# A decoder block: self scores two heads at a time, the last tile by halves, split first weights, and products of ones in PE's gaps

## What was changed

Self scores are computed for two units at a time: the products of the two alternate, each on its own 32 rows of the array and in its own bank. The last half of the last tile's experts (`f_down` of tile 3, expert 1) and the last norm are done for 128 tokens at a time, with statistics of their own; the normalising step moves from ScalarE, which used a scale and a bias that GpSimd prepared, to one VectorE instruction, and each half has a store of its own. The first weights (`qk`) come in two transfers, and the products for the queries wait for the first alone. At 24 places in PE's list, eight of them ahead of its first real step, PE does two 128x512 products of ones into `bank_out`, whose result nobody reads. The ones are written first of all on VectorE, and PE waits for them instead of for the last of the early constants. All times in `LOADS` and `PLAN` are new, so the order of steps changes in many places on every engine; among them, the first softmax's exponential now stands ahead of the load of `aout` on ScalarE.

```diff
--- before.py
+++ after.py
-    (("x", 0), 0.300, 3.343, "dve", 4.031),
-    (("qk", 0), 0.780, 5.622, "pool", 6.757),
-    (("aout", 0), 15.180, 20.789, "pool", 24.808),
+    (("x", 0), 0.300, 3.343, "dve", 4.019),
+    (("qk", 0), 0.780, 4.483, "pool", 6.397),
+    (("aout", 0), 15.660, 22.615, "pool", 23.800),
...
+FIRST_DOWNS, STORES, LASTS = DOWNS[:-1], range(NT - 1), range(2)
+FILLS = range(24)
...
-        ("a_project", TILES, (6.734, 34.511, 58.841, 95.323)),
-        ("a_scores", A_UNITS, (17.170, 18.084, 20.414, 25.072, 40.678, 43.008, 45.641, 49.008, 67.315, 70.353,
-            77.148, 78.062, 110.985, 115.554, 120.327, 122.476)),
+        ("a_project", TILES, (6.091, 34.713, 59.828, 96.389)),
+        ("a_scores", A_PAIRS, (16.076, 17.388, 40.758, 47.490, 68.166, 80.333, 112.539, 121.331)),
...
+        ("f_last", LASTS, (275.962, 277.412)),
+        ("fill", FILLS, (0.424, 1.305, 2.185, 3.066, 3.947, 4.770, 5.210, 5.651, 12.468, 16.947, 19.650, 25.316,
+            25.757, 29.610, 30.050, 30.490, 33.918, 39.747, 44.712, 49.427, 50.307, 52.076, 52.726, 53.964)),
     ),
...
-        ("soft_exp", SOFT, (21.462, 25.338, 27.331, 31.085, 45.657, 50.251, 52.334, 54.042, 71.951, 75.323, 80.105,
+        ("soft_exp", SOFT, (20.394, 24.173, 27.580, 29.643, 46.346, 49.808, 53.465, 55.077, 72.966, 76.388, 81.021,
...
+        ("f_last", LASTS, (277.605, 279.055)),
+        ("last_end", LASTS, (280.144, 281.290)),
...
+        ("last_norm", LASTS, (278.839, 280.436)),
...
+        ("store", STORES, (264.416, 269.492, 279.639)),
+        ("store_last", LASTS, (280.599, 281.746)),
...
+assert ORDER["pe"].index(("fill", FILLS[-1])) < ORDER["pe"].index(("x_out", 0))
...
-    "a_project": ("dve",) * 3, "a_scores": ("dve",), "turn": ("dve",),
+    "a_project": ("dve",) * 3, "a_scores": ("dve",) * 2, "turn": ("dve",),
...
@@ sync: loads @@
+                    elif ITEMS[i][0] == "qk":
+                        sp.dma_start(item_stage(i)[:, :, 0:D], item_source(i)[:, :, 0:D]).then_inc(s_q_staged, 16)
+                        sp.dma_start(item_stage(i)[:, :, D:2 * D], item_source(i)[:, :, D:2 * D])\
+                            .then_inc(s_staged[slot_of(i)[0]], 16)
...
@@ sync: stores @@
+                elif name == "store_last":
+                    sp.wait_ge(s_last_normed, k + 1)
+                    sp.dma_start(out[(NC - 2 + k) * 128:(NC - 1 + k) * 128, :], resid[:, NC - 2 + k, :])\
+                        .then_inc(s_stored, 16)
...
@@ scalar: loads @@
+                    part = slice(0, item_stage(k).shape[2])
+                    if ITEMS[k][0] == "qk":
+                        act.wait_ge(s_q_staged, 16)
+                        act.activation(item_parts(k)[0][:, :, 0:D], item_stage(k)[:, :, 0:D], ACT.Copy)\
+                            .then_inc(s_q_high, 1)
+                        part = slice(D, 2 * D)
                     wait_staged(act, k)
                     wait_item_room(act, k)
-                    act.activation(item_parts(k)[0], item_stage(k), ACT.Copy).then_inc(s_high, 1)
+                    act.activation(item_parts(k)[0][:, :, part], item_stage(k)[:, :, part], ACT.Copy)\
+                        .then_inc(s_high, 1)
...
@@ vector @@
             raw = scores[:, :, :].rearrange("p a n -> p (a n)")[:, 0:RW]
+            dve.memset(one16[:, :], 1.0).then_inc(s_one, 1)
             dve.memset(raw, 0.0).then_inc(s_zero, 1)
...
+                elif name == "f_last":
+
+                    c = NC - 2 + k
+                    job = job_of(name, k)
+                    wait_filled(dve, job)
+                    wait_read(dve, job_of("f_down", (NT - 1, 0)))
+                    dve.scalar_tensor_tensor(resid[:, c, :], bank_of(job)[:, 0:D], routed[:, NT - 1, k, 1:2],
+                                             resid[:, c, :], ALU.mult, ALU.add).then_inc(freed["dve"], 1)
+                    wait_read(dve, job)
+                    dve.bn_stats(last_stats[:, k, :], resid[:, c, :]).then_inc(s_last_stats, 1)
+                    dve.wait_ge(s_last_stats, k + 1)
+                    dve.bn_aggr(last_moments[:, k, :], last_stats[:, k, :]).then_inc(s_last_moments, 1)
+
+                elif name == "last_end":
+                    c = NC - 2 + k
+                    dve.wait_ge(s_last_rstd, k + 1)
+                    dve.tensor_scalar(resid[:, c, :], resid[:, c, :], last_moments[:, k, 0:1], last_rstd[:, k:k + 1],
+                                      ALU.subtract, ALU.mult).then_inc(s_last_normed, 1)
+
...
@@ gpsimd @@
+                elif name == "last_norm":
+                    pool.wait_ge(s_last_moments, k + 1)
+                    pool.tensor_scalar(last_var[:, k:k + 1], last_moments[:, k, 1:2], LN_EPS, None, ALU.add)\
+                        .then_inc(s_last_var, 1)
+                    pool.wait_ge(s_last_var, k + 1)
+                    pool.tensor_tensor(last_rstd[:, k:k + 1], last_var[:, k:k + 1], minus_half[:, 0:1], ALU.pow)\
+                        .then_inc(s_last_rstd, 1)
+
...
@@ tensor @@
-            pe.wait_ge(s_made, 1)
+            pe.wait_ge(s_one, 1)
             for name, k in ORDER["pe"]:
-                if name == "a_project":
-
-
+                if name == "fill":
+
+                    for _ in range(2):
+                        pe.matmul(out_bank[:, :], one16[:, :].to_broadcast([128, 128]),
+                                  one16[:, :].to_broadcast([128, 512]), start=True, stop=True)
+
+                elif name == "a_project":
+
+
+                    pe.wait_ge(s_made, 1)
                     tile = slice(k * T, (k + 1) * T)
                     steps = [(step, which) for step in range(4) for which in range(2) if step < 3 or not which]
                     for step, which in sorted(steps, key=lambda x: (0 if k else min(x[0], 2), x[1])):
                         job = job_of(name, k, which)
                         if step == 0:
                             wait_high(pe, "x", k)
-                            wait_high(pe, "qk")
+                            if which:
+                                wait_high(pe, "qk")
+                            else:
+                                pe.wait_ge(s_q_high, 1)
                             wait_bank(pe, job)
                         elif step < 3:
                             wait_item(pe, *(("x", k) if step == 2 else ("qk", 0)))
@@ -1282,18 +1358,21 @@

                 elif name == "a_scores":

-                    job = job_of(name, k)
-                    wait_read(pe, job_of("a_project", k // 4, 1))
-                    wait_bank(pe, job)
-                    rows32 = slice(32 * (k % 4), 32 * (k % 4) + 32)
+                    wait_read(pe, job_of("a_project", k // 2, 1))
+                    for unit in range(2):
+                        wait_bank(pe, job_of(name, k, unit))
                     for b in range(4):
                         for i in range(2):
                             tok = slice(i * T + b * S, i * T + (b + 1) * S)
                             at = 4 * i + b
-                            done = product(bank_of(job)[:, at * S:(at + 1) * S],
-                                           lambda l, _: a_q[rows32, l, 4 * i + b, :],
-                                           lambda l, _: a_k[rows32, l, tok], 1, True)
-                    done.then_inc(filled, 1)
+                            for n, (low_q, low_k) in enumerate(SPLITS):
+                                for unit in range(2):
+                                    r = 2 * (k % 2) + unit
+                                    done = pe.matmul(bank_of(job_of(name, k, unit))[:, at * S:(at + 1) * S],
+                                                     a_q[32 * r:32 * r + 32, low_q, at, :],
+                                                     a_k[32 * r:32 * r + 32, low_k, tok], start=n == 0, stop=n == 2)
+                                    if at == 7 and n == 2:
+                                        done.then_inc(filled, 1)

                 elif name == "turn":
                     job = job_of(name, k)
@@ -1475,6 +1554,14 @@
                         done = product(to, lambda l, c: hid_parts(t, e)[:, l, c, j * 128:(j + 1) * 128],
                                        lambda l, c: w_down[:, e, l, c, :], FC, True)
                     done.then_inc(filled, 1)
+
+                elif name == "f_last":
+                    job = job_of(name, k)
+                    wait_item(pe, "down", 1)
+                    pe.wait_ge(s_hid, max(UPS.index((NT - 1, 1, f)) for f in range(2)) + 1)
+                    wait_bank(pe, job)
+                    product(bank_of(job)[:, 0:D], lambda l, c: hid_parts(NT - 1, 1)[:, l, c, k * 128:(k + 1) * 128],
+                            lambda l, c: w_down[:, 1, l, c, :], FC, True).then_inc(filled, 1)


 # ---- launch: one core; the host lays the inputs out, and computes nothing ----
```

More of the change, by code:

```diff
@@ L76 @@
[L76 to L86, removed]
@@ L87 @@
-    (("down", 1), 155.369, 161.998, "pool", 163.243),
```

(182 more changed lines are left out.)

102 lines of the change are left out of this document (7 added, 95 removed).

## The program it belongs to

```python
x = _layernorm(x + _L0_attn_ref(x, ...))                 # 16 heads of 16, causal: scores, softmax, values, w_out
x = _layernorm(x + _L0_xattn_ref(x, ctx_2048, ...))      # 16 query heads of 128 on 4 key/value heads, RMS norm of q and k
x = _layernorm(x + _L0_ffn_ref(x, ...))
# self scores
scores = jnp.einsum('bhqd,bhkd->bhqk', q, k) / math.sqrt(Hd)
# ffn: a gate chooses one of two experts for each token
out0 = jnp.einsum('bsf,hf->bsh', h0, W0b) + b0b          # h0 = gelu(x W0a + b0a)
out1 = jnp.einsum('bsf,hf->bsh', h1, W1b) + b1b          # h1 = relu(x W1a + b1a)
return out0 * mask0 + out1 * (1.0 - mask0)
```

## Baseline

| what | value |
|---|---|
| median of 3 runs | 304.42 us (304.41 to 304.76) |
| profiled execution, its own time | 302.34 us |
| its span in the profile | 300.4 us |
| PE busy | 271.2 us (90%) |
| DVE, ACT, POOL busy | 230.8, 216.0, 217.9 us |
| PE busy in the first 60 us | 45.1 us |
| PE busy from 60 to 290 us | 223.1 us of 230 |
| mean granted TensorE clock | 0.98 |

### Its profile

One profiled execution on the slowest core, in us unless ns is written; L12 is line 12 of the kernel. 1 busy time (PEld: TensorE's weight loads), 2 busy tenths in 40 slices (PEclk: granted clock), 3 DMA queues, 4 the chain that ended last, 5 costly groups with the idle time before them and its releaser, 6 DMA issues.

```text
span 300.4 us, 8160 instructions
## 1 busy us (share of the span) xinstructions
PE 271.2 (90%) x3072; PEld 251.7 (84%) x3072; DVE 230.8 (77%) x481; ACT 216.0 (72%) x479; POOL 217.9 (73%) x231
## 2 busy tenths in 40 slices
PE   1978986899989999999999999999989999997990
PEld 1856875798979999989989989889979889997990
DVE  2577989679998998898989677685597767675652
ACT  4648786889989795849888769988848774445431
POOL 4376478846999767689879999979759996148241
PEclk9999999599999999999999999999999999999996
DMA  6932423342200002000022004000000000001102
GB/s 189 295 82 61 144 96 105 97 140 59 61 4 2 0 2 72 2 1 3 2 65 79 1 2 143 1 2 0 2 2 0 4 2 0 2 0 37 35 1 71
DMA packets 13038, 14.04 MB, mean 47 GB/s; under 512 B 2372, under 2 KB 10440, under 8 KB 13000
## 3 DMA queue, kind: packets, MB, share of 16 engines
q1 hardware_dynamic: 13000, 13.53, 15.2%
HBM read 12.47 MB, written 1.05 MB: 45 GB/s over the span
## 4 chain that ended last, share of the span: by engine, by line
PE 43%; POOL 14%; DVE 12%; issue 12%; ACT 11%; SPq 6%; DMA 1%; ACTq 0%; POOLq 0%; DVEq 0%
PE bank L1240 23%; PE bank_out L1448 8%; PE bank L1307 3%; PE bank L1432 3%; DVE queries L1046 2%; POOL sq_lo L1199 2%; PE bank L1265 2%; POOL scores L1142 2%; POOL q_rms L1206 2%; ACT queries L794 2%; POOL scores L1152 1%; PE bank L1323 1%; SPq L642 1%; POOL scores L1147 1%; PE bank L1356 1%
## 5 line engine op out<-in xcount | busy, mean ns | idle before, releaser
L1240 PE MATMUL bank<-acts,w_xq 128*128 128x256 f32 x384 | 50.0, 287 | 0.5 <-issue 0.5
L1448 PE MATMUL bank_out<-w_xo,attn 128*128 128x256 f32 x384 | 48.7, 282 | 0.9 <-issue 0.5
L1240 PEld LDWEIGHTS bank<-acts,w_xq 128*128 128x128 f32 x384 | 47.2, 192 | 1.4 <-issue 1.4
L1448 PEld LDWEIGHTS bank_out<-w_xo,attn 128*128 128x128 f32 x384 | 46.0, 188 | 1.3 <-issue 1.3
L1199 POOL TENSOR_TENSOR sq_lo<-sq,sq_hi 128x512 f16<-128x512 f32 x32 | 37.2, 1170 | 8.5 <-ACT sq_hi L804 8.0
L1147 POOL TENSOR_TENSOR scores<-scores,peak 128x512 f32<-128x512 f32 x32 | 33.9, 1058 | 9.8 <-DVE peak L960 9.7
L794 ACT ACTIVATE queries<-bank,cols 128x256 f16<-128x256 f32 x64 | 30.8, 481 | 2.7 <-PE bank L1240 1.8
L796 ACT ACTIVATE sq<-bank,cols 128x256 f32<-128x256 f32 x64 | 31.2, 487 | 0.0
L1046 DVE SCALAR_TENSOR_TENSOR queries<-bank,cols,queries 128x256 f16<-128x256 f32 x64 | 27.5, 475 | 4.1 <-ACT sq L796 3.8
L755 ACT ACTIVATE scores<-scores 128x512 f32<-128x512 f32 x32 | 20.0, 635 | 11.8 <-POOL scores L1147 11.7
L1206 POOL TENSOR_TENSOR q_rms<-q_ms,minus_half 128x8 f32<-128x8 f32 x16 | 26.4, 1650 | 2.7 <-DVE q_ms L1056 2.6
(11 more groups left out here) (132 smaller groups left out, 655.4 us busy)
## 6 DMA issues: line engine op xcount, KB each, us to landing
stage<-in_Wo SPq DMA_DIRECT2D x4, 512.0 KB, 3.8
stage<-in_Wq SPq DMA_DIRECT2D x4, 512.0 KB, 3.9
resid<-in_x SPq DMA_DIRECT2D x4, 256.0 KB, 4.5
stage<-in_WdownT SPq DMA_DIRECT2D x2, 512.0 KB, 3.7
stage<-in_WupT SPq DMA_DIRECT2D x2, 512.0 KB, 4.1
out<-resid SPq DMA_DIRECT2D x4, 256.0 KB, 2.1
stage<-in_ctxT SPq DMA_DIRECT2D x3, 256.0 KB, 3.8
stage<-in_xT SPq DMA_DIRECT2D x3, 256.0 KB, 3.0
```

Source lines behind the costliest of these rows:

```text
L1240: done = pe.matmul(out_ap, still(a, c), moving(b, c), start=start and c == 0 and i == 0, stop=c == chunks - 1 and i == len(SPLITS) - 1)
L1448: done = pe.matmul(out_bank[:, j * D:(j + 1) * D], attn_x[:, a, j, h, :], w_xo_v[:, g, b, h, :], start=g == j == h == i == 0, stop=g == XK ...
```

## A guess before measuring

PE was taken to carry the kernel from 60 to 290 us, with POOL and DMA also limiting the start. 304.4 - 1.7 (start) - 2.3 (clock) - 2.2 (end) - 0.4 (pairs) + 0.4 (late fills) = 298.2 us, range 295.2 to 301.4.

## On the chip

The kernel now needs 3.3% less time.

The changed kernel takes 293.36 us (292.97 to 295.03, four runs) against 304.42 us, where a fourth run of the kernel before took 300.88 us; the ratio to the kernel before is 0.967, with a 95% interval of 0.961 to 0.974. The forecast was 298.2 us with a range of 295.2 to 301.4, so the gain is larger than the range allowed. The profiled execution took 295.03 us, the longest of its four, with a span of 293.2 us, and that of before was one of its shorter ones, so the two traces lie 7.2 us apart where the medians lie 11.1 us apart.

A forecast was written before the change was run, and what follows sets the result against it.

The forecast's parts named there:

- the term for the pairs: Self scores: 24 small products already take only 0.87 us, so eight pairs give 0.4 us at most; late fills take 0.4 back.
- The clock term: PE at half clock at 56 to 58 us: fills in the gaps ahead should keep the clock up, 2.3 us.
- The start: First twelve products at full pace (up to 1.4 us), split weights, output weights' wait behind the first exponential: 1.7 us taken.
- The end: After PE's last product: half the tile on DVE, no bias step, shorter ACT step, 2.2 us saved.
- the four savings: End: 0.4 us at the first step, as much in statistics, bias step (0.5) gone, ACT's 1.09 to about 0.4.
- The way to slower: Half the fills stand where PE has work, clock falls anyway: 6 us come, 4 go, about 306 us; slower 0.06.

## Afterwards

### Why the forecast was too small

The forecast summed to a gain of 6.2 us and named 298.2 us; the kernel took 293.36 us against 304.42 us, and 292.82 against 302.51 us in a second measurement, with which the variants below were compared. There the 9.7 us divide so:

| part | forecast us | measured us | how |
|---|---|---|---|
| two units' products in turn | 0.4 | 3.5 | changed kernel with the units one after the other: 296.33 us |
| fills, early and late | about 3.3 | 2.4 | changed kernel without any fill: 295.20 us |
| last tile by halves | 2.2 | 2.5 | from PE's last product to the end of the span, in traces; never undone alone |
| order of steps, split weights | about 0.3 | 0.8 | what is left of 302.51 us less 299.19 us, with both of the above undone, after the 2.5 |
| pairs and fills together, beyond their sum | 0 | 0.5 | 299.19 us less 292.82 us is 6.4 us |

The last two lines are differences of medians within the spread of the runs.

**The pairs are the main cause of the miss.** The step that failed is the term for the pairs. The forecast read 24 small products in 0.87 us as fast already and allowed 0.4 us for all eight pairs, a figure that no row gave. That read a limit of the order as a limit of the engine. With the products of the two units one after another, 48 took 1.47 us; in turn on two groups of 32 rows, 48 take 0.87 us, the same as 24 alone had. The last product's own 0.19 us is in both, so the mean spacing falls from 27 ns to 14.5 ns, and in the changed kernel's trace the starts follow each other after 3 and 26 ns by turns: two products go at once. That is 0.6 us a pair at full clock, 4.8 us for eight. With the alternation alone undone the kernel took 296.33 us against 292.82 us, 3.5 us more; between executions of like clock it was 2.4 to 2.9 us. With the fills left out as well, undoing it cost 4.0 us (299.19 against 295.20 us). A good part of the rest goes where PE waits anyway: four of the eight pairs stand in the first 60 us, and of their 2.4 us only 0.5 to 0.6 us had arrived when the first query products of cross attention began (57.17 us with the alternation, 57.76 us without; 57.87 and 58.37 us where the fills were left out too).

The Trainium skill, "TensorE: Matmul & The Clock Gate", Part 3 on packing small matmuls, says that matmuls on different row groups run concurrently, with starts about 4 ns apart. This trace agrees, with 3 ns. By this sentence of the Trainium skill, as an estimate with the 0.87 us of 24 products, 48 take about 0.87 us, and the forecast would have had some 0.6 us a pair. The change also puts the two units in two banks, as the Trainium skill, "TensorEngine Tiling (Array Packing)", Gotcha 1, asks; no run here tried one bank.

**The clock term had the direction, and half of the mechanism.** The forecast let the fills remove a halved stretch between 52 and 59 us, for 2.3 us. These are the stretches at 0.50 ahead of PE's last product in the eight traces, from the clock's own records:

| kernel | clock at 0.50, us |
|---|---|
| before | 52.7 to 59.5 |
| changed, first trace | 82.2 to 89.0 |
| changed, second trace | 48.9 to 52.4, 83.1 to 86.5 |
| alternation undone | none |
| no fills | 49.9 to 60.1, 84.0 to 87.4 |
| alternation undone and no fills | 50.4 to 60.6, 84.5 to 91.3 |
| first eight fills alone | 26.8 to 30.2, 50.7 to 57.5, 84.8 to 88.2 |
| sixteen late fills alone | none |

So the late fills shorten the stretch near 50 us or take it away. The last of them is at 55 us, and around 85 us, where there are none, the clock fell in five of the seven traces of changed kernels. In the first trace it is at 0.50 behind a wait of 1.97 us for a softmax on GpSimd, in a place without fills. The changed kernel spent 6.8 us at half clock in both of its traces, as long as the kernel before in its one; without the fills it was 13.7 us. All fills together are worth 2.4 us, where the forecast had 3.3 us, and how that divides between the first eight (294.54 us with them alone) and the sixteen late ones (294.07 us) stays open.

**The start gained nothing at the start.** The forecast gave 1.7 us, mostly for the first products at full pace and the weights in two pieces. The twelve products did go from 2.93 to 1.70 us, and the first product began at 5.61 us, not 6.34. Neither counted: the twelve wait for the low part of the weights, from GpSimd, until 8.86 us (8.75 before), and behind them ScalarE waits for the transfer of the cross-attention key weights, until 11.55 us (10.89 before), before it reads the projections. The first self scores began at 16.05 us, 0.48 us later than before, and at 15.64 to 16.26 us in the seven traces of changed kernels, always later than the 15.57 us before. Whether the one more transfer ahead in the queue caused that was not tried apart. The new order gave a little: the first exponential runs at 20.49 us, not 22.54, since it no longer stands behind the output weights. With fills and alternation undone, the first query products of cross attention, where PE becomes full, began at 58.37 us against 58.89 us before. In the changed kernel it was 57.18 us, so most of those 1.7 us came from the alternation and the fills.

**The end was right.** The forecast had 2.2 us from halving the last tile and dropping the bias step and ScalarE's pass; the four savings that it named add up to 2.0 us. It measured 2.5 us: 4.8 us from PE's last product to the end of the span, not 7.3 us, of which 2.2 us lie ahead of the last step on data and 0.3 us behind it. The steps are VectorE 0.48, statistics 0.43, power on GpSimd 0.57, and one VectorE step of 0.41 us in place of ScalarE's 1.09.

**The way to slower did not come.** The forecast's strongest case for a slower kernel had half of the fills in places where PE has work, for 6 us. Taking all fills away made the kernel 2.4 us slower, so what they displace is less than what they give.

The range was too narrow on the fast side because every term was treated as nearly known, while one of them, the pairs, rested on a row of one row group alone. The trace before also had two units right behind each other, 48 products in 1.47 us, and where the two row groups met its starts were 8 to 21 ns apart, not 29 ns.

### What to carry over

When products use only 32 or 64 of the 128 rows, ask first whether neighbours in the list stand on different row groups (here they also had different banks, which was not tried apart): changing the order of the same instructions took 48 products from 1.47 to 0.87 us, worth 3.5 us of the kernel by the medians, more than the fills' 2.4 us. Price a faster start at the first later step that everybody waits for (here the landing of another weight), not at the step that got faster. Work put in gaps to keep the clock up acts in those gaps alone, and the halved stretch can come at the next place with waits (82.2 to 89.0 us here), so look at the clock of the whole trace and of several executions.

### What was not expected of the hardware

- The clock differs between executions of one and the same kernel, and mostly the time with it: the changed kernel took 291.73 and 291.99 us at a mean clock of 0.999, and 293.66 and 293.95 us at 0.987 and 0.988. Two profiles that are to be compared can differ by 2 us in this way. The mean is no exact measure: with the sixteen late fills alone there were 291.75 us at 0.992 and 292.46 us at 0.998, and it counts a halved stretch behind PE's last product, which costs nothing.
- The first products of the kernel run at about half pace (twelve in 2.93 us, later 1.70 us) though the granted clock's row reads 1.00 there. That 1.00 is no measurement: the clock's records begin at 11.73 us in the trace before, and the view counts the time ahead of them as full. The starts of the 128x256 products are 213 ns apart up to there and 120 ns after, so the level was 0.50 until then.
- Products of ones ahead of the first real product bring that moment forward, but not always alike: the records begin at 3.69, 3.86, 4.56 and 6.31 us in the four traces with them and at 12.34 to 13.24 us in the three traces of changed kernels without. The ones' own starts change from 427 to 219 ns at these moments, so sixteen of them took 5.01 us in one execution and 6.28 us in another, which put off the first real product from 5.61 to 6.84 us; the self scores came no later for it.
- Two products on different row groups start 3 ns apart, and the next two 26 ns later, so each row group keeps the pace of one product in 29 ns that it has alone.
